# Order of sums, reciprocals and projections in a wide attention, a compact layout of its last pair's sums, and an earlier issue of loads by GpSimd

## The chip, the cores and the metric

The kernel runs on 8 cores of one Trainium2 chip (two dies, cores 0 to 3 and 4 to 7). Each core works on one sequence of the batch, 512 tokens of 128 features, with no exchange between the cores. The metric is the device time in microseconds of the slowest core, the median over runs.

## The reference

Eight residual blocks in a row, each on the layer norm of x:

```
x = x + patch_attention(norm(x))      # 16 heads of 8, within patches of 128 tokens
x = x + product_key_ffn(norm(x))
x = x + wide_attention(norm(x))       # 16 heads of 64, over the 512 tokens
x = x + product_key_ffn(norm(x))
x = x + attention(norm(x))            # 16 heads of 8
x = x + linear_ffn(norm(x))
x = x + attention(norm(x))
x = x + linear_ffn(norm(x))

wide_attention:
    q, k, v = x @ kernel[0], x @ kernel[1], x @ kernel[2]     # per head
    attn = softmax(q k^T / (64 * 64 * 16))
    out  = concat_heads(attn @ v) @ WO
```

## The kernel before

Each block is a stage. A stage gives every engine its own program, a list of instructions with waits on semaphores, and the engines run through their lists side by side. The order in each list is written by hand.

**The wide attention** (`wide_attention`) works through 8 pairs of heads. A pair's work is spread over several steps, and each step has four quarters, `u` = 0 to 3. In step `s`:

- TensorE, in each quarter: the scores for the exponentials of pair s (`scores_for_exp`, L1689, eight matmuls), the scores for the maxima of pair s+1, in the last quarter of s+2 (`scores_for_max`, L1665), and the product of pair s-1's exponentials with the values (`weigh_values`, L1706). In quarter 0 follows the query projection of pair s+2, in quarter 1 the sums of pair s-1 (`add_sums`, L1720) and then the key projection of pair s+2 (`projection`, L1652). In quarter 2 the maxima of pair s+1 are transposed (`turn_maxima`, L1671), which needs all four. In quarter 3 a part of the values is made in the first steps.
- VectorE: in each quarter the maxima over the scores (`maxima`, L1552); in quarters 0 and 1 the second, small part of the projections (`second_part`, L1547: the bank less what ScalarE has copied); in quarter 2 the copy of the transposed maxima (`max_row`, L1560); in quarters 1 and 2 the reciprocals of the sums of pair s-1, half of them each (`invert_sums`, L1568); in quarter 3 the multiplication by them (`normalise`, L1574).
- ScalarE: the exponentials (L1520) and the first parts of the projections (L1507).
- GpSimd: adds up the exponentials of a head over the four key tiles (L1493, L1496), so that `add_sums` has one tile to sum over partitions instead of four.
- SyncE: copies the transposed maxima into `max_rows`, where the exponentials' scores take them off in a matmul.

`add_sums` multiplies by a 128x64 tile of ones, so the sum over the keys lands on all 64 partitions of a head, for 512 queries. For the last pair `add_last_sums` (L1733) does this in three goes (n = 0, 1, 2), the first with the partial sums and the others with the exponentials of the last key tiles themselves. The tail then alternates, for each of four token tiles, a reciprocal, a multiplication and, on TensorE, the output product (`project_out`, L1744), and adds to x (`add_out`, L1580) in two halves. After `add_last_sums(2)` TensorE still has the last `weigh_values`, pair 6's output product and pair 7's.

**The first stage** (`narrow_attention` with `start`) loads x and its own weights by SyncE's queue (L1814, L153 to L159, then weights of the second stage). GpSimd sets constants, helps the norm (L764), waits for the output bias, adds it to x (L354), and after that calls `prefetch`, which is `load_later`: 15 loads of weights of the second and fifth stage (L828 to L830, L153 to L159). SyncE copies the transposed maxima of each step into `q_rows` (L342); the scores for the exponentials wait for that.

Of the kernel before, what the change touches and what calls it, by code (L numbers as in the profile page):

```python
# [15 lines left out]
ALU = mybir.AluOpType  # L16
# [202 lines left out]
def narrow_attention(program, stage, weights, spread, local, start=None, prefetch=None):  # L219
# [51 lines left out]
    with ctx:  # L271
# [72 lines left out]
        @s.gpsimd  # L344
        def _(pool):
            if start is not None:
                start.set_constants(pool)
            norms.pool_part(pool)
            if start is not None:
                spread.set_values(pool)  # L350

            pool.wait_ge(bias_ready, 1)
            pool.wait_ge(xn_done, TILES)
            pool.tensor_tensor(x[:], x[:], bias[:].unsqueeze(1).to_broadcast([P, TILES, P]),  # L354
                               ALU.add).then_inc(bias_added, 1)
            if prefetch is not None:
                prefetch(pool)

        @s.scalar
        def _(act):  # L360
# [998 lines left out]
def wide_attention(program, stage, weights):  # L1359
# [14 lines left out]
    with ctx:  # L1374
# [13 lines left out]
        probs = s.sb("probs", [P, 2, 2, TILES, SEQ])  # L1388
        part_sums = s.sb("part_sums", [P, 2, 2, SEQ])
        rsum = s.sb("rsum", [P, SEQ])  # L1390
        normed = s.sb("normed", [P, PAIRS, SEQ])

        ps_max = program.banks[:, 0:2 * SEQ]
# [4 lines left out]
        ps_sums = s.ps()  # L1398

        ps_y = (ps_proj["q"], ps_proj["k"])  # L1400
        ps_turned = ps_heads_max[0]
        ps_last_pv, ps_last_sums = ps_heads_max
        first_banks = {("q", 0): ps_exp[0], ("k", 0): ps_exp[1], ("q", 1): ps_proj["k"], ("k", 1): ps_pv}
# [25 lines left out]
        sums_full = s.sem("sums_full")  # L1429
        rsum_done = s.sem("rsum_done")  # L1430
        normed_done = s.sem("normed_done")
        y_full = s.sem("y_full")

        def tile(t):
# [14 lines left out]
        def value_at(step, u):  # L1449

            if step == 0:
                return u if u >= 2 else None
            return FIRST_V + step - 1 if u == 3 and step <= FIRST_V else None
# [49 lines left out]
        @s.scalar  # L1503
        def _(act):
            def first_part(n, pair):
                act.wait_ge(proj_full[n], pair + 1)
                act.activation(part_a[n][:, pair % SLOTS, :], bank_of(n, pair), ACT.Copy).then_inc(a_done[n], 1)  # L1507

            def copy_v(n):
                c = V_ORDER[n]  # L1510
                act.wait_ge(v_full, n + 1)
                act.activation(v[:, c // 2, SEQ * (c % 2):SEQ * (c % 2 + 1)], v_bank(n), ACT.Copy).then_inc(v_done, 1)

            def exponential(pair, kt, h):
                act.wait_ge(exp_full, 2 * (pair * TILES + kt) + h + 1)
                if kt == 0 and h == 0 and pair >= 2:

                    act.wait_ge(pv_full, pair - 1)
                    act.wait_ge(part_done, 2 * (pair - 1))
                act.activation(probs[:, pair % 2, h, kt, :], ps_exp[h], ACT.Exp, scale=SCALE).then_inc(exp_done, 1)  # L1520

            act.wait_ge(weights.loaded, 16 * weights.LOADS)
            for n in "qk":
                act.activation(parts[n][:, 0], weights.whole[n][:], ACT.Copy).then_inc(w_a_done, 1)
            act.wait_ge(xnT_full, 1)
            act.activation(xnT_part[:, 0, :], ps_proj["q"], ACT.Copy).then_inc(xa_done, 1)
            first_part("q", 0)
            first_part("k", 0)
            act.activation(parts["v"][:, 0], weights.whole["v"][:], ACT.Copy).then_inc(w_a_done, 1)
            first_part("q", 1)  # L1530
            first_part("k", 1)
            copy_v(0)
            copy_v(1)
            for step in range(PAIRS):
                for u in range(TILES):
                    exponential(step, u, 0)
                    exponential(step, u, 1)
                    if u < 2 and step + 2 < PAIRS:
                        first_part("qk"[u], step + 2)
                    if value_at(step, u) is not None:  # L1540
                        copy_v(value_at(step, u))

        @s.vector
        def _(dve):
# [15 lines left out]
                dve.tensor_copy(maxT[:, pair % 2, :], ps_turned[0:2 * TILES, 0:P]).then_inc(maxT_done, 1)  # L1560

            def invert_sums(pair, tiles):
                bank = ps_last_sums if pair == LAST else ps_sums
                columns = slice(P * tiles.start, P * tiles.stop)
                dve.wait_ge(sums_full, pair + 1)
                if pair:
                    dve.wait_ge(normed_done, TILES * pair)
                dve.reciprocal(rsum[:, columns], bank[:, columns]).then_inc(rsum_done, tiles.stop - tiles.start)  # L1568

            def normalise(pair, tiles):  # L1570
                columns = slice(P * tiles.start, P * tiles.stop)
                dve.wait_ge(pv_full, pair + 1)
                dve.wait_ge(rsum_done, TILES * pair + tiles.stop)
                dve.tensor_tensor(normed[:, pair, columns], pv_bank(pair)[:, columns], rsum[:, columns], ALU.mult)\  # L1574
                    .then_inc(normed_done, tiles.stop - tiles.start)

            def add_out(half):
# [27 lines left out]
            for step in range(PAIRS):  # L1605
                for u in range(TILES):
                    if max_unit_at(step, u) is not None:
                        maxima(*max_unit_at(step, u))
                    if u < 2 and step + 2 < PAIRS:
                        second_part("qk"[u], step + 2)  # L1610
                    if u == 2 and step + 1 < PAIRS:
                        max_row(step + 1)
                    if u in (1, 2) and step:
                        invert_sums(step - 1, slice(2 * (u - 1), 2 * u))
                    if u == 3 and step:
                        normalise(step - 1, slice(0, TILES))
            for t in range(TILES):
                invert_sums(LAST, slice(t, t + 1))
                normalise(LAST, slice(t, t + 1))
                if t == 2:  # L1620
                    add_out(0)
            add_out(1)

        @s.tensor
        def _(pe):
# [98 lines left out]
            def add_last_sums(n):  # L1724
# [5 lines left out]
                    pe.wait_ge(exp_done, 2 * (TILES * LAST + n + 2))  # L1730
                for h in range(2):
                    source = part_sums[:, LAST % 2, h, :] if n == 0 else probs[:, LAST % 2, h, n + 1, :]
                    last = pe.matmul(ps_last_sums[rows(h), :], ones[:], source, start=(n == 0), stop=(n == 2))  # L1733
                if n == 2:
                    last.then_inc(sums_full, 1)

            def project_out(pair, tiles):
                if pair == 0:
# [1 line left out]
                    pe.wait_ge(b_done["k"], PAIRS)  # L1740
                    pe.wait_ge(v_done, 2 * FIRST_V)
                for t in tiles:
                    pe.wait_ge(normed_done, TILES * pair + (t + 1 if pair == LAST else TILES))
                    last = pe.matmul(ps_y[t // 2][:, tile(t % 2)], normed[:, pair, tile(t)], wo[:, pair, :],  # L1744
                                     start=(pair == 0 and t % 2 == 0),
                                     stop=(pair == LAST and t % 2 == 1))
# [26 lines left out]
            for step in range(PAIRS):  # L1773
                for u in range(TILES):
# [6 lines left out]
                        turn_maxima(step + 1)  # L1781
                    if step == LAST and u:
                        weigh_values(LAST, u - 1)
                    if u == 1 and step:
                        add_sums(step - 1)
                    if step == LAST and u == 3:
                        add_last_sums(0)
# [8 lines left out]
                        project_out(4 + u, range(TILES))  # L1796
            add_last_sums(2)
            weigh_values(LAST, 3)
            project_out(PAIRS - 2, range(TILES))
            project_out(LAST, range(TILES))  # L1800

# [123 lines left out]
```

## Time and profile before

| | us |
|---|---|
| median of 3 runs (485.60 to 490.13) | 487.84 |
| the profiled execution | 487.89 |
| its span on the slowest core, 6 | 486.1 |
| spans of the eight cores | 479.1 to 486.1 |
| TensorE busy in the span | 425.3 (87%) |
| VectorE busy | 297.8 (61%) |
| ScalarE busy | 222.4 (46%) |
| GpSimd busy | 89.5 (18%) |

The profile gives each instruction's start and duration on each engine, and for the time in which an engine was idle, what ended it. The chain of work that ended last is followed back from the last instruction: each step goes to what released it, or to the instruction before it on its engine. "issue" in it is time for which the profile shows no wait. PEclk is the share of TensorE's full clock that was granted. A matmul of 32-bit floats leaves two records in the trace, one of the rounded type (fp32r) one. In the slowest core's span the wide attention lies between about 110 and 262 us.

### The profile page before, as it was taken

To read this page: it belongs to the slowest core of one execution; us is meant where nothing else is said; L and a number is where in the kernel's file an instruction comes from. 1 tells how busy PE (TensorE), PEld (TensorE's weight loads), DVE (VectorE), ACT (ScalarE), POOL (GpSimd) and SP (SyncE) were. 2 spreads that over 40 slices of the span, in tenths; PEclk is the share of its full clock that TensorE was granted. 3 is DMA by queue.
4 is the path that set the end of the run, shared out by engine and by line. 5 is a ranking of instruction groups with operands and counts; after the bars stand their busy time and mean duration, and the time that the engine had idled before them with its cause. 6 is when DMAs were issued, how large, how long until landed. Compare 5 with 4: busy or idle time off the path is not lost.

```text
span 486.1 us, 6191 instructions; the slowest of 8 cores (479.1 to 486.1 us)
## 1 busy us (share of the span) xinstructions
PE 425.3 (87%) x2194; PEld 230.4 (47%) x2194; DVE 297.8 (61%) x676; ACT 222.4 (46%) x416; POOL 89.5 (18%) x91
## 2 busy tenths in 40 slices
PE   6688698996788998898997978999999869999984
PEld 3465435993453444344543358854433245443332
DVE  3551379666657556646436896758897054889803
ACT  2354358443353433342220593355777415577740
POOL 3800100004065444445421000010000021000001
PEclk8755997887788888888997979995599997559998
DMA  4510340000000000000002100000000000000000
GB/s 102 103 20 3 72 102 0 2 1 0 0 2 0 0 2 1 2 0 2 0 1 56 20 1 1 1 0 1 3 1 2 1 1 0 1 2 3 1 1 22
DMA packets 14382, 6.50 MB, mean 13 GB/s; under 512 B 9008, under 2 KB 13744, under 8 KB 14352
## 3 DMA queue, kind: packets, MB, share of 16 engines
q1 hardware_dynamic: 13680, 4.66, 4.3%
q0 software_dynamic: 672, 1.45, 1.5%
q8 instruction: 18, 0.29, 0.2%
q14 instruction: 12, 0.10, 0.1%
HBM read 5.71 MB, written 0.26 MB: 12 GB/s over the span
## 4 chain that ended last, share of the span: by engine, by line
PE 68%; DVE 17%; ACT 5%; issue 5%; DMA 2%; POOL 1%; DVEq 0%; ACTq 0%; SPq 0%; POOLq 0%
PE banks L597 11%; PE banks L1689 7%; PE banks L664 7%; PE banks L1706 6%; PE banks L1143 4%; PE banks L545 4%; PE banks L1652 3%; DVE wide_rowmax L1552 3%; PE banks L1154 3%; DVE ffn_pair L943 2%; PE banks L673 2%; PE banks L640 2%; PE banks L604 2%; DVE ffn_top L1023 2%; PE banks L1665 2%
## 5 line engine op out<-in xcount | busy, mean ns | idle before, releaser
L464 DVE TENSOR_REDUCE attn_rowmax<-banks 128x1 f32<-128x512 f32 x128 | 81.4, 681 | 16.1 <-PE banks L597 15.7
L409 ACT ACTIVATE attn_probs<-banks 128x512 f32<-128x512 f32 x128 | 67.8, 602 | 25.2 <-PE banks L604 25.0
L597 PE MATMUL banks<-attn_k_rows,attn_q_rows 64*128 64x512 f32 x128 | 63.6, 583 | 0.4 <-DVE attn_rowmax L464 0.4
L764 POOL TENSOR_TENSOR norm_rstd<-norm_var_eps,power 128x4 f32<-128x4 f32 x8 | 9.1, 1140 | 292.8 <-DVE norm_var_eps L757 292.8
L604 PE MATMUL banks<-attn_q_rows,attn_k_rows 64*128 64x512 f32 x128 | 59.5, 544 | 0.9 <-ACT attn_probs L409 0.9
L1520 ACT ACTIVATE wide_probs<-banks 128x512 f32<-128x512 f32 x64 | 34.7, 595 | 53.1 <-PE banks L1689 53.1
L1552 DVE TENSOR_REDUCE wide_rowmax<-banks 128x2 f32<-128x1024 f32 x32 | 38.5, 1203 | 19.8 <-PE banks L1665 19.7
L597 PEld LDWEIGHTS banks<-attn_k_rows,attn_q_rows 64*128 64x128 f32 x128 | 26.8, 240 | 34.6 <-issue 23.8
L1496 POOL TENSOR_TENSOR wide_part_sums<-wide_part_sums,wide_probs 128x512 f32<-128x512 f32 x28 | 35.0, 1270 | 26.0 <-ACT wide_probs L1520 26.0
L1706 PE MATMUL banks<-wide_probs,wide_v 128*64 128x512 f32 x128 | 37.9, 681 | 0.0
L1568 DVE RECIPROCAL wide_rsum<-banks 128x256 f32<-128x256 f32 (+1 forms) x18 | 28.1, 1564 | 10.9 <-PE banks L1720 8.2
L664 PE MATMUL banks<-attn_probs,spread_v_one 128*32 128x512 f32 x256 | 34.5, 629 | 0.0
L604 PEld LDWEIGHTS banks<-attn_q_rows,attn_k_rows 64*128 64x128 f32 x128 | 25.1, 220 | 8.4 <-issue 5.0
L1493 POOL TENSOR_TENSOR wide_part_sums<-wide_probs 128x512 f32<-128x512 f32 x16 | 20.0, 1270 | 43.5 <-ACT wide_probs L1520 43.5
L1143 PE MATMUL banks<-ffn_diag,ffn_gate 128*128 128x128 f32 x192 | 25.0, 292 | 0.0
L1143 PEld LDWEIGHTS banks<-ffn_diag,ffn_gate 128*128 128x128 f32 x192 | 24.2, 207 | 0.1
L988 ACT ACTIVATE ffn_gate<-ffn_pair,ffn_neg_best 128x512 f32<-128x512 f32 x32 | 20.4, 707 | 7.6 <-PE banks L1148 7.6
L1048 DVE SCALAR_TENSOR_TENSOR ffn_gate<-ffn_pair,ffn_best,ffn_gate 128x512 f32<-128x512 f32 x32 | 21.9, 741 | 0.0
L732 PE MATMUL banks<-ident 128*128 128x512 f32 x30 | 18.7, 746 | 3.7 <-POOL ident L1821 1.5
L1689 PE MATMUL banks<-wide_q_a,wide_k_a 64*128 64x512 f32 x64 | 17.5, 542 | 1.1 <-DMA wide_max_rows<-wide_maxT 1.1
L943 DVE TENSOR_TENSOR ffn_pair<-ffn_sim 128x2048 f32<-128x2048 f32 x8 | 18.3, 2283 | 0.0
L460 DVE TENSOR_REDUCE patch_rowmax<-banks 128x4 f32<-128x512 f32 x16 | 10.8, 681 | 9.6 <-PE banks L596 9.6
(249 smaller groups left out, 715.4 us busy)
## 6 DMA issues: line engine op xcount, KB each, us to landing
wide_w_q_whole<-in_L_attn_b_kernel_dram SPq DMA_DIRECT2D x1, 512.0 KB, 4.9
wide_w_k_whole<-in_L_attn_b_kernel_dram SPq DMA_DIRECT2D x1, 512.0 KB, 6.5
wide_w_v_whole<-in_L_attn_b_kernel_dram SPq DMA_DIRECT2D x1, 512.0 KB, 7.9
wide_w_wo<-in_L_attn_b_WO_dram SPq DMA_DIRECT2D x2, 256.0 KB, 6.2
lin_w_w<-in_L_ffn_W_dram SPq DMA_DIRECT2D x2, 256.0 KB, 3.0
attn_q_rows<-attn_maxT SPq DMA_DIRECT2D x32, 2.0 KB
x<-in_L_attn_a_x_dram SPq DMA_DIRECT2D x1, 256.0 KB, 2.6
ffn_w_wq<-in_L_ffn_Wq_dram SPq DMA_DIRECT2D x1, 256.0 KB, 4.4
```

The source lines that it names most:

```text
L409: act.activation(probs[:, slot, first:first + SEQ], ps_exp[(UNITS * step + unit) % 3], ACT.Exp, scale=D ** -0.5).then_inc(exp_done, 1)
L464: dve.tensor_reduce(rowmax[:, step % 2, u:u + 1], bank, AX.X, ALU.max).then_inc(max_done, 1)
L597: return pe.matmul(bank, q[:, tile(unit)], k, start=True, stop=True)
L604: return pe.matmul(bank, k[:, tile(unit)], q, start=True, stop=True)
L664: last = pe.matmul(pv_banks[group][32 * j:32 * (j + 1), :], lhs, probs[:, slot, SEQ * kt:SEQ * (kt + 1)], start=(kt == 0), stop=(kt == TIL ...
L1143: pe.matmul(ps_gate[b][:, P * c:P * (c + 1)], gate[:, b, h, P * c:P * (c + 1)], diag[:, b, h, :], start=(h == 0 and c == 0), stop=False)
L1496: last = pool.tensor_tensor(part, part, p[:, kt, :], ALU.add)
L1520: act.activation(probs[:, pair % 2, h, kt, :], ps_exp[h], ACT.Exp, scale=SCALE).then_inc(exp_done, 1)
L1552: dve.tensor_reduce(rowmax[:, pair % 2, :, t], ps_max.rearrange("p (h k) -> p h k", h=2), AX.X, ALU.max).then_inc(max_done, 1)
L1568: dve.reciprocal(rsum[:, columns], bank[:, columns]).then_inc(rsum_done, tiles.stop - tiles.start)
L1689: last = pe.matmul(ps_exp[h], left, right, start=(n == 0), stop=(n == 3))
L1706: last = pe.matmul(pv_bank(pair)[rows(h), :], v[:, kt, D * head:D * (head + 1)], probs[:, pair % 2, h, kt, :], start=(kt == 0), stop=(kt = ...
```

## The change

Three edits, two of them in the wide attention.

1. In steps 1 to 7 `add_sums` is called in quarter 0 instead of 1, ahead of the query projection. VectorE takes `max_row` and `invert_sums` before `second_part` in a quarter, not after it.
2. For the last pair the sums are laid out with one column for each head and token tile: the exponentials are the weights, and one column of ones moves, which makes 8 matmuls in each of the three goes. One reciprocal of 128x8 inverts them. `spread_last` brings the inverses back onto 64 partitions by matmuls with the identity, with the inverse repeated over 64 columns as weights. ScalarE copies these two halves, VectorE multiplies in two halves, and the two additions to x come last.
3. In the first stage GpSimd calls `prefetch` before the wait for the bias and the addition, not after.

```diff
@@ narrow_attention, GpSimd
+            if prefetch is not None:
+                prefetch(pool)
             pool.wait_ge(bias_ready, 1)
             pool.wait_ge(xn_done, TILES)
             pool.tensor_tensor(x[:], x[:], bias[:].unsqueeze(1).to_broadcast([P, TILES, P]),
                                ALU.add).then_inc(bias_added, 1)
-            if prefetch is not None:
-                prefetch(pool)
@@ wide_attention
+        rsum_last = s.sb("rsum_last", [P, 2 * TILES])
+        ps_spread = (ps_sums, ps_exp[0])
@@ ScalarE, after the steps
+            for half in range(2):
+                act.wait_ge(spread_full, half + 1)
+                if half == 0:
+                    act.wait_ge(normed_done, TILES * LAST)
+                act.activation(rsum[:, 2 * P * half:2 * P * (half + 1)], ps_spread[half][:, 0:2 * P], ACT.Copy)\
+                    .then_inc(spread_done, 1)
@@ VectorE, the steps and the tail
                     if max_unit_at(step, u) is not None:
                         maxima(*max_unit_at(step, u))
-                    if u < 2 and step + 2 < PAIRS:
-                        second_part("qk"[u], step + 2)
                     if u == 2 and step + 1 < PAIRS:
                         max_row(step + 1)
                     if u in (1, 2) and step:
                         invert_sums(step - 1, slice(2 * (u - 1), 2 * u))
+                    if u < 2 and step + 2 < PAIRS:
+                        second_part("qk"[u], step + 2)
                     if u == 3 and step:
                         normalise(step - 1, slice(0, TILES))
-            for t in range(TILES):
-                invert_sums(LAST, slice(t, t + 1))
-                normalise(LAST, slice(t, t + 1))
-                if t == 2:
-                    add_out(0)
-            add_out(1)
+            dve.wait_ge(sums_full, PAIRS)
+            dve.reciprocal(rsum_last[:], ps_last_sums[:, 0:2 * TILES]).then_inc(rsum_last_done, 1)
+            for half in range(2):
+                columns = slice(2 * P * half, 2 * P * (half + 1))
+                dve.wait_ge(pv_full, PAIRS)
+                dve.wait_ge(spread_done, half + 1)
+                dve.tensor_tensor(normed[:, LAST, columns], ps_last_pv[:, columns], rsum[:, columns], ALU.mult)\
+                    .then_inc(normed_done, 2)
+            for half in range(2):
+                add_out(half)
@@ TensorE, add_last_sums
-                    last = pe.matmul(ps_last_sums[rows(h), :], ones[:], source, start=(n == 0), stop=(n == 2))
+                    for t in range(TILES):
+                        column = 2 * t + h
+                        last = pe.matmul(ps_last_sums[:, column:column + 1], source[:, tile(t)], ones[:, 0:1],
+                                         start=(n == 0 and column == 0), stop=(n == 2 and column == 2 * TILES - 1))
@@ TensorE, new
+            def spread_last(half):
+                if half == 0:
+                    pe.wait_ge(rsum_last_done, 1)
+                    pe.wait_ge(rsum_done, TILES * LAST)
+                    pe.wait_ge(exp_done, 2 * TILES * PAIRS)
+                for t in range(2):
+                    for h in range(2):
+                        column = 2 * (2 * half + t) + h
+                        last = pe.matmul(ps_spread[half][rows(h), tile(t)],
+                                         rsum_last[:, column:column + 1].to_broadcast([P, D]), ident[:],
+                                         start=True, stop=True)
+                last.then_inc(spread_full, 1)
@@ TensorE, project_out
-                    pe.wait_ge(normed_done, TILES * pair + (t + 1 if pair == LAST else TILES))
+                    pe.wait_ge(normed_done, TILES * pair + (2 * (t // 2 + 1) if pair == LAST else TILES))
@@ TensorE, the steps and the tail
-                    if u == 1 and step:
+                    if u == 0 and step:
                         add_sums(step - 1)
...
             add_last_sums(2)
             weigh_values(LAST, 3)
+            spread_last(0)
+            spread_last(1)
             project_out(PAIRS - 2, range(TILES))
             project_out(LAST, range(TILES))
```

## Rows read from the trace of the kernel before

**Rows 1.** Spans and mean granted clock of the cores

```profile
core 4: 484.4 us, clock 0.847
core 6: 486.1 us, clock 0.827
```

**Rows 2.** Chain that ended last, core 6, one step (start, us, what)

```profile
181.07 1.05 PE banks L1720 x4
...
184.73 1.33 issue
```

**Rows 3.** VectorE, core 6, order of time, same step (start, us, instruction, idle before)

```profile
179.90 1.23 DVE L1552 TENSOR_REDUCE wide_rowmax<-banks 128x2 f32<-128x1024 f32 x1 [0.22 <-PE banks L1665]
183.79 0.69 DVE L1547 TENSOR_TENSOR wide_k_b<-banks,wide_k_a 128x512 fp32r<-128x512 f32 x1 [2.67 <-ACT wide_k_a L1507]
184.40 1.75 DVE L1568 RECIPROCAL wide_rsum<-banks 128x256 f32<-128x256 f32 x1
186.06 1.16 DVE L1552 TENSOR_REDUCE wide_rowmax<-banks 128x2 f32<-128x1024 f32 x1
```

**Rows 4.** TensorE's transpositions: one of core 6, then two of core 4

```profile
170.53 0.30 PE L1671 MATMUL banks<-ident,wide_rowmax 128*8 128x128 f32 x1 [1.42 <-DVE wide_rowmax L1552]
...
187.01 0.27 PE L1671 MATMUL banks<-ident,wide_rowmax 128*8 128x128 f32 x1 [1.77 <-DVE wide_rowmax L1552]
...
202.12 0.27 PE L1671 MATMUL banks<-ident,wide_rowmax 128*8 128x128 f32 x1 [1.79 <-DVE wide_rowmax L1552]
```

**Rows 5.** Windows (us; PE, PEld, DVE, ACT, POOL busy; PEclk), core 4, core 6

```profile
154.00:171.00 17.00, 15.21 (x74) 6.79 (x76) 10.64 (x12) 6.14 (x11) 7.50 (x6) 0.90 0.00 0
...
154.00:171.00 17.00, 15.59 (x73) 7.19 (x74) 10.32 (x11) 6.13 (x11) 7.57 (x7) 0.81 0.00 0
```

**Rows 6.** GpSimd, core 6, order of time, last partial sums of a pair

```profile
172.81 2.51 POOL L1496 TENSOR_TENSOR wide_part_sums<-wide_part_sums,wide_probs 128x512 f32<-128x512 f32 x2 [1.97 <-ACT wide_probs L1520]
```

**Rows 7.** Chain that ended last, core 6, tail of the wide attention

```profile
253.00 2.60 PE banks L1733 x12
...
261.92 0.43 DVE x L1580
```

**Rows 8.** Chain that ended last, core 6, two groups of short matmuls

```profile
49.34 1.02 PE banks L661 x24
...
245.93 1.09 PE banks L1744 x8
```

**Rows 9.** Weight loads and matmuls by line, core 6 (ns min/median/max)

```profile
L1744 PEld LDWEIGHTS banks<-wide_w_wo,wide_normed x48: 186/192/272, 234.5 to 261.2; 128*128 128x128 f32 x48
L1744 PE MATMUL banks<-wide_w_wo,wide_normed x48: 275/275/457, 234.6 to 261.4; 128*128 128x128 f32 x48
...
L1671 PEld LDWEIGHTS banks<-ident,wide_rowmax x8: 83/83/83, 125.7 to 234.5; 128*8 128x8 f32 x8
```

**Rows 10.** ScalarE, core 6, order of time, two copies of 128x256

```profile
8.32 0.85 ACT L368 ACTIVATE patch_xnT<-banks 128x256 f32<-128x256 f32 x2 [4.24 <-PE banks L524]
```

**Rows 11.** Chain that ended last, core 6, copies of maxima, first and wide stage

```profile
19.84 5.09 DMA patch_q_rows<-patch_maxT
...
126.44 1.58 DMA wide_max_rows<-wide_maxT
```

**Rows 12.** TensorE, core 6, order of time, first stage

```profile
13.13 0.38 PE L550 MATMUL banks<-patch_w_raw,patch_w_bv 128*128 128x128 f32 x2
...
25.12 0.44 PE L596 MATMUL banks<-patch_k_rows,patch_q_rows 32*128 32x128 f32 x1 [3.93 <-DMA patch_q_rows<-patch_maxT]
```

**Rows 13.** GpSimd, core 6, first stage: the addition, and the last of 15 loads

```profile
14.22 1.26 POOL L354 TENSOR_TENSOR x<-x,patch_bias 128x512 f32<-128x512 f32 x1 [6.22 <-DVE patch_bias L446]
...
23.93 0.54 POOL L159 DMA_DIRECT2D attn_w_bo<-in_L_attn_a_bo_dram  x1
```

**Rows 14.** Page, span of core 6 in 40 slices of 12.15 us, tenths

```profile
PE   6688698996788998898997978999999869999984
...
PEclk8755997887788888888997979995599997559998
```

More of the change, by code:

```diff
@@ L1431, in wide_attention @@
         normed_done = s.sem("normed_done")
+        rsum_last_done = s.sem("rsum_last_done")
+        spread_full = s.sem("spread_full")
+        spread_done = s.sem("spread_done")
         y_full = s.sem("y_full")
@@ L1562, in invert_sums @@
             def invert_sums(pair, tiles):
-                bank = ps_last_sums if pair == LAST else ps_sums
                 columns = slice(P * tiles.start, P * tiles.stop)
@@ L1567, in invert_sums @@
                     dve.wait_ge(normed_done, TILES * pair)
-                dve.reciprocal(rsum[:, columns], bank[:, columns]).then_inc(rsum_done, tiles.stop - tiles.start)
+                dve.reciprocal(rsum[:, columns], ps_sums[:, columns]).then_inc(rsum_done, tiles.stop - tiles.start)
             def normalise(pair, tiles):
@@ L1573, in normalise @@
                 dve.wait_ge(rsum_done, TILES * pair + tiles.stop)
-                dve.tensor_tensor(normed[:, pair, columns], pv_bank(pair)[:, columns], rsum[:, columns], ALU.mult)\
+                dve.tensor_tensor(normed[:, pair, columns], ps_pv[:, columns], rsum[:, columns], ALU.mult)\
                     .then_inc(normed_done, tiles.stop - tiles.start)
```

## The prediction

> **What bounds the kernel now.** I first read the spans and clocks of the cores. The slowest, core 6, takes 486.1 us and sets the time. Core 4, whose clock is higher, is 1.7 us behind it, so both have to be followed [rows 1]. The profiled execution counts 487.89 us, 1.8 us more than the span; the median of the three runs is 487.84 us, so sums against this execution can be read against the median as they stand.
>
> Next I read the chain that ended last, inside the wide attention. One step (one pair of heads) of core 6 is TensorE nearly all the way, but after the projection of the keys, which follows the sums' matmuls, the chain leaves it and holds 1.33 us called "issue" [rows 2]. VectorE's own order of time explains that: the reciprocal of the sums, 1.75 us, stands between the subtraction and the last of the four maxima [rows 3]. TensorE's transposition of the maxima waits for these, idle for 1.42 us on core 6 and 1.8 us on core 4 [rows 4]. This happens in steps 1 to 5, five times, where a projection and a reciprocal meet in the second quarter of the step. Step 0 has no reciprocal, steps 6 and 7 have no projection.
>
> The windows show what else the idle time does. Core 6 is granted 0.81 of the clock throughout; core 4 changes between its two levels, 1.2 and 2.4 GHz, and averages 0.90 over a step of about 17 us [rows 5]. Between the two turns of core 4 in [rows 4] its step took 15.11 us, with no loss to the clock in between.
>
> In the tail of the stage the last sums end at 255.60 (253.00 and 2.60), the last addition to x at 262.35 [rows 7]. In the first stage, the chain holds one copy of maxima of 5.09 us [rows 11], for which TensorE idles 3.93 us [rows 12], while GpSimd issues the later weights' loads [rows 13].
>
> **The change part by part.** *Order in steps 1 to 5.* The sums' matmuls move from the second quarter to the first, at the same cost (1.05 us on core 6), so TensorE's total in a step stays. VectorE then inverts before it subtracts. On core 6, worked out on the step of [rows 3]: the third maximum can start 1.05 later than now, at 180.95, and ends at 182.2; reciprocal to 183.85, subtraction to 184.5, last maximum 184.65 to 185.85. TensorE's own work up to the transposition ends 1.42 us before 187.28, which is 185.86. So the idle 1.42 us falls to some 0.05: 1.37 by 5 steps is **6.85 us**. What could be late next: the partial sums that the moved matmuls read are there at 175.3, and the matmuls come at about 177.3, a margin of 2 us [rows 6] (about 1 us in steps 6 and 7, which are shorter); if that cover were gone, TensorE would wait for the shortfall in each step. The copied maxima keep all of the last quarter, as now. The query projection comes 1.05 us later, and so do its copy on ScalarE and its reader.
>
> On core 4, at full clock, TensorE needs less, and VectorE's chain (1.23, 1.75, 0.69, 1.16 us) ends about 0.5 us after it: 1.25 us of 1.8 goes, 6.2 us in five steps, and a step takes 13.9 us. If its stretches at the lower level go with the idle time, 0.10 of 17 us, 1.7, comes back in each of three or four steps, 6 us more.
>
> A rule of the Trainium skill speaks against this part: "TensorE: Matmul & The Clock Gate", in Part 1 on the peak-current limiter, has a whole die held at 13/16 of the clock once three of its cores run dense matmuls. By that rule a denser TensorE would put every core at core 6's step, 16.75 less 1.37 or 15.4 us, where I reckon 13.9 for core 4. The trace agrees in the level (0.81) but not in the extent: core 4 of the same die averaged 0.90.
>
> *Last pair's sums.* Now 12 records (each of these float matmuls leaves two) with 512 moving columns take 2.60 us. After: 24 matmuls with 128 weight columns and one moving column, so 48 records, and no row has that form. Upper row: a record with as many weights and 128 moving columns costs 1.09/8 = 0.136 us [rows 8]. Lower row: loading 128 weight columns took 192 ns against 83 for 8 columns, so the columns alone are 0.109 us [rows 9]. A record with 32 weight columns, 1.02/24 = 0.043 us, is the far low end, and a record that paid its whole duration of 275 ns the far high end. I take 0.125, nearer the upper row: 6.0 us, which is 3.4 more, in a stretch where TensorE has no idle time to absorb it (near bounds 5.2 to 6.5, far 2.1 to 13.2).
>
> *Inverse and spreading.* Four reciprocals that alternated with multiplications are gone; one of 128x8 hides under the last product with the values (4 records of 2.60/12, 0.87 us). Then 16 records spread it (64 weight columns, between 0.043 and 0.136; I take 0.09, 1.4 us; ends 0.7 and 2.2). ScalarE's two copies of 128x256, 0.43 us each [rows 10], and VectorE's multiplications (0.43, as the addition of this shape) run while TensorE does pair 6's output product, 1.09; without that cover they would add 1 us. From the end of the sums: 0.87 + 1.4 + 1.09 + 1.09 (pair 7) + 0.1 of hops + 0.43 = 5.0 us, where it is 262.35 - 255.60 = 6.75 now: 1.8 less. With both parts the tail is **1.6 us longer**; near bounds 0.1 to 2.9. TensorE is denser here, so its clock may stay up further into the next stage; I count nothing for it.
>
> *First stage.* GpSimd now adds the bias at 14.22 and issues fifteen loads until 24.5 [rows 13]. Moved ahead, they take the same 9 us from about 8.0 to 17.1; then comes the addition, until 18.4, which nobody needs before the stage ends at 55 us: free. They pass nothing of SyncE's queue but meet its first loads; the output weights and their bias are read at 13.13 [rows 12], and each us by which these slid past that would count. At 19.84, when the copy of the maxima starts, only the last small loads are under way. With nothing beside it a copy of the same size took 1.58 us, so at most 5.09 - 1.58 = 3.5 us goes. I take **2.9**; lower end 1 if most of the delay stays. The clock is at half from about 24 to 49 us, with TensorE mostly busy [rows 14]; I count nothing for it.
>
> Sum for core 6: 487.89 - 6.85 + 1.6 - 2.9 = 479.7; I say **479.5 us**.
>
> **The rivals.**
> 1. *Forecast, 0.48:* a core at 0.81 sets the end, 476 to 483 us.
> 2. *No core is held at 0.81, and the low stretches go with the idle time, 0.22:* core 4, 486.2 with the 1.8 us around it, less 12.2, less 2.9, plus 1.6, is 472.7 us. For it: core 4's step between its two turns. Against: core 6 had 0.81 all through.
> 3. *All cores at 0.81 in this stage, 0.08:* that is the page's rule as a mechanism; core 4 saves about 3 us there and core 6 still ends last, 479.5.
> 4. *The single-column matmuls or the wait give the gain back, 0.17:* at 0.275 us a record the sums cost 13.2 and the spreading 4.4, the tail is 11.8 longer, total 489.9. At 0.2 us it is about 485. Or VectorE's wait moves to another maximum and half of 6.85 goes: 483.
> 5. *Other sign, 0.05:* the 0.81 level holds on to the end, in the attention of 326 to 480 us, because more cores are dense. Work bound by TensorE at full clock then takes 1/0.81, 23% more: with 100 us of such work 23 more, about 503 us. It passes the gain from 36 us of such work on, and is slower by 1% from 57. Against it: the two slices from 231 to 255 us had TensorE at nine tenths and a clock of nine tenths or more [rows 14].
>
> **How the numbers follow.** A measurement here tells about 1% from no change. Cases 1, 2 and 3 lie below 483, and of 4 a part: faster 0.83. Within 1% (483 to 492.7) lie the rest of 4 and a part of 5: 0.13. Slower: 0.04. The range 470 to 485.5 holds cases 1 to 3 and the milder half of 4; the forecast's own is 476 to 483.
>
> **What would show it.** Right: in steps 1 to 5 the transposition has under 0.3 us of idle time at 0.81 (some 0.5 at full clock), with steps of 15.4 us (13.9); 48 records of sums in 5.2 to 6.5 us; the first stage's copy of maxima under 3 us. Wrong: TensorE waiting for partial sums or for copied maxima instead, single-column records over 0.14 us, a first stage that waits for its bias, or a lower granted clock on cores that ran at the upper level before.

## The result, and the profile after

The changed kernel takes 475.31 us (median of four runs, 474.09 to 479.52) where the kernel before takes 487.76 beside it: a ratio of 0.973, 95% interval 0.967 to 0.978, or 12.5 us less. The profiled execution counts 474.34 us and its slowest core is now core 1. (Ratios and their intervals, here and below, leave out executions in which a die was held at a lower clock; the medians beside them don't, so the two need not match.)

Spans and mean granted clock of the cores, changed kernel:

```profile
core 1: 472.6 us, clock 0.860
core 2: 468.7 us, clock 0.876
...
core 6: 468.1 us, clock 0.879
core 7: 466.4 us, clock 0.879
```

Against [rows 1] core 6 has come down by 18 us and its clock is no longer below the others. The page's slices of core 1:

```profile
PE   5898787986889999999998798999999689999984
...
PEclk8755599997699999999979989975999858569998
```

In [rows 14] the slices of the wide attention's steps change between 8 and 9 for TensorE and are 8 for the clock; here both are 9 from the thirteenth slice to the twentieth. The window of core 1 that covers the steps says the same, and its turns of the maxima give the steps (columns as in [rows 5] and [rows 4]):

```profile
138.00:220.00 82.00, 79.62 (x435) 38.19 (x433) 58.55 (x57) 35.18 (x64) 45.72 (x37) 1.00 0.01 1
```

```profile
150.12 0.27 PE L1685 MATMUL banks<-ident,wide_rowmax 128*8 128x128 f32 x1 [0.39 <-DVE wide_rowmax L1563]
163.82 0.27 PE L1685 MATMUL banks<-ident,wide_rowmax 128*8 128x128 f32 x1 [0.38 <-DVE wide_rowmax L1563]
177.52 0.27 PE L1685 MATMUL banks<-ident,wide_rowmax 128*8 128x128 f32 x1 [0.38 <-DVE wide_rowmax L1563]
```

Steps of 13.70 us and 0.38 us of idle time before the turn, at full clock; on all eight cores the steps are 13.6 to 13.7 us and the idle time 0.37 to 0.40. VectorE's order of time around the second turn answers to [rows 3]:

```profile
159.20 1.23 DVE L1563 TENSOR_REDUCE wide_rowmax<-banks 128x2 f32<-128x1024 f32 x1
160.34 1.75 DVE L1578 RECIPROCAL wide_rsum<-banks 128x256 f32<-128x256 f32 x1
162.01 0.63 DVE L1558 TENSOR_TENSOR wide_k_b<-banks,wide_k_a 128x512 fp32r<-128x512 f32 x1
162.55 1.22 DVE L1563 TENSOR_REDUCE wide_rowmax<-banks 128x2 f32<-128x1024 f32 x1
```

The reciprocal now stands where VectorE had waited for ScalarE's copy of the keys, and the four instructions follow each other without a gap. The last maximum ends at 163.77, the turn starts at 163.82: at full clock it is VectorE's own work that the turn waits for now.

The tail, in the chain that ended last on core 1, against [rows 7]:

```profile
236.76 6.06 PE banks L1749 x48
242.82 1.90 PE banks L1720 x4
244.73 1.71 PE banks L1763 x16
246.43 2.43 PE banks L1775 x12
248.96 0.40 DVE x L1590
249.41 0.42 DVE x L1590
```

From the start of the last sums to the end of the last addition it is 13.07 us (236.76 to 249.83) where it was 9.35 (253.00 to 262.35). The same product of four matmuls that takes 1.01 us elsewhere takes 1.90 behind the 48 records. The windows of core 1 show what the clock did:

```profile
232.00:236.00 4.00, 4.00 (x22) 1.47 (x22) 0.00 (x0) 2.09 (x4) 0.00 (x0) 1.00 0.02 4
236.00:240.00 4.00, 4.00 (x34) 3.31 (x30) 0.69 (x1) 0.01 (x1) 0.00 (x0) 1.00 0.00 0
240.00:244.00 4.00, 4.00 (x24) 3.26 (x26) 0.21 (x1) 0.00 (x0) 0.00 (x0) 0.68 0.00 0
244.00:248.00 4.00, 4.00 (x25) 3.16 (x22) 0.85 (x2) 0.77 (x2) 0.00 (x0) 0.50 0.00 0
```

TensorE is busy 4.00 us of 4.00 in each, and yet the granted clock (last but two) goes from 1.00, 2.4 GHz, to 0.50, 1.2 GHz, while the single-column matmuls run. TensorE's order of time splits the 48 records into the first go and the other two:

```profile
236.69 1.95 PE L1749 MATMUL banks<-wide_ones,wide_part_sums 128*128 128x1 f32 x16
238.50 4.32 PE L1749 MATMUL banks<-wide_ones,wide_probs 128*128 128x1 f32 x32
```

The first 16, all at full clock, start 1.81 us before the others (238.50 less 236.69), which is 0.113 us a record. The last records on core 0, where the clock had fallen earlier, ran at 1.2 GHz and took 0.19 us each.

The first stage on core 1, the chain's copy of maxima and GpSimd's order of time, against [rows 11] and [rows 13]:

```profile
20.77 1.93 DMA patch_q_rows<-patch_maxT
```

```profile
17.46 0.54 POOL L159 DMA_DIRECT2D attn_w_bo<-in_L_attn_a_bo_dram  x1
18.01 1.27 POOL L356 TENSOR_TENSOR x<-x,patch_bias 128x512 f32<-128x512 f32 x1
```

Core 1 of before had 4.99 us for this copy.

By stage, from one norm to the next (its reciprocal root on GpSimd, L764), medians over the eight cores; "tail" is from the turn of the maxima in step 5, the last step that has a projection, to the next norm. It includes steps 6 and 7 and belongs to the wide stage:

| us | first | second | wide | its tail |
|---|---|---|---|---|
| before | 52.6 | 50.2 | 153.3 | 43.3 |
| changed | 51.0 | 50.5 | 143.5 | 46.2 |

So the wide stage gives 9.8 us and the first 1.6. From the slowest core of before, 6, to the slowest of the changed kernel, 1, the span is 13.5 us shorter: 10.5 in the wide stage, 2.1 in the second (core 6 was at 0.81 there) and 1.0 in all that lies behind the wide one. Up to the end of the first stage these two cores are level: core 1's stage is 1.0 us shorter, but its first norm came 1.1 us later. The span of the median core fell by 16.9 us, and 3.3 of that lie in the stages behind the wide one, in which no edit was made and where cores of one kernel differ by almost 4 us a stage. So the 12.5 us are no exact sum of the parts.

### The profile page after: what moved, and what is told of

The parts are those of the page before. It is cut to its first block, busy times and chain, and to the rows that moved or that the text cites. A ratio compares the mean times of both kernels' runs of the same rounds, so it can differ in the third digit from the quotient of the medians.

```text
span 472.6 us, 6288 instructions; the slowest of 8 cores (466.3 to 472.6 us)
## 1 busy us (share of the span) xinstructions
PE 419.1 (89%) x2246; PEld 233.6 (49%) x2246; DVE 293.4 (62%) x671; ACT 223.2 (47%) x418; POOL 89.8 (19%) x91
## 4 chain that ended last, share of the span: by engine, by line
PE 68%; DVE 18%; issue 5%; ACT 5%; DMA 2%; POOL 1%; DVEq 0%; ACTq 0%; SPq 0%; POOLq 0%
PE banks L597 10%; PE banks L664 7%; PE banks L1703 7%; PE banks L1720 5%; PE banks L1143 4%; PE banks L545 3%; PE banks L1666 3%; PE banks L1154 2%; PE banks L673 2%; DVE wide_rowmax L1563 2%; PE banks L1775 2%; DVE wide_rsum L1578 2%; DVE ffn_pair L943 2%; DVE ffn_top L1023 2%; PE banks L1651 2%
## 5 line engine op out<-in xcount | busy, mean ns | idle before, releaser
L764 POOL TENSOR_TENSOR norm_rstd<-norm_var_eps,power 128x4 f32<-128x4 f32 x8 | 9.1, 1140 | 295.7 <-DVE norm_var_eps L757 295.7
L597 PE MATMUL banks<-attn_k_rows,attn_q_rows 64*128 64x512 f32 x128 | 61.5, 564 | 0.8 <-DVE attn_rowmax L464 0.8
L597 PEld LDWEIGHTS banks<-attn_k_rows,attn_q_rows 64*128 64x128 f32 x128 | 25.8, 230 | 33.7 <-issue 22.5
L1720 PE MATMUL banks<-wide_probs,wide_v 128*64 128x512 f32 x128 | 34.8, 630 | 0.0
L1498 POOL TENSOR_TENSOR wide_part_sums<-wide_probs 128x512 f32<-128x512 f32 x16 | 20.2, 1284 | 46.2 <-ACT wide_probs L1525 46.2
L1578 DVE RECIPROCAL wide_rsum<-banks 128x256 f32<-128x256 f32 x14 | 24.3, 1739 | 3.4 <-PE banks L1734 3.4
L1143 PE MATMUL banks<-ffn_diag,ffn_gate 128*128 128x128 f32 x192 | 23.0, 277 | 0.0
L1143 PEld LDWEIGHTS banks<-ffn_diag,ffn_gate 128*128 128x128 f32 x192 | 22.1, 192 | 0.2
L1703 PE MATMUL banks<-wide_q_a,wide_k_a 64*128 64x512 f32 x64 | 16.3, 505 | 1.3 <-DMA wide_max_rows<-wide_maxT 1.1
L477 DVE RECIPROCAL attn_rsum<-banks 128x16 f32<-128x16 f32 x8 | 2.0, 246 | 23.2 <-PE banks L673 23.2
```

What stands on the lines that cost most here:

```text
L597: return pe.matmul(bank, q[:, tile(unit)], k, start=True, stop=True)
L1143: pe.matmul(ps_gate[b][:, P * c:P * (c + 1)], gate[:, b, h, P * c:P * (c + 1)], diag[:, b, h, :], start=(h == 0 and c == 0), stop=False)
L1578: dve.reciprocal(rsum[:, columns], ps_sums[:, columns]).then_inc(rsum_done, tiles.stop - tiles.start)
L1703: last = pe.matmul(ps_exp[h], left, right, start=(n == 0), stop=(n == 3))
L1720: last = pe.matmul(pv_bank(pair)[rows(h), :], v[:, kt, D * head:D * (head + 1)], probs[:, pair % 2, h, kt, :], start=(kt == 0), stop=(kt = ...
```

## The experiments

The theory after the result: VectorE's order alone takes the idle time, and with it the low stretches, out of the steps; the compact sums lose by the granted clock, not by the price of a record; the loads give what the copy of the maxima loses. Rivals were: the moved sums of TensorE have a part in the steps; the compact sums cost by their weights alone; the three edits depend on each other. The chip of the first four runs was slower and less even than the one of the result (the kernel before took 498.2 us there), so I read the traces stage by stage beside the times.

**One part at a time.** Edit 1 alone:

> Only the order in steps 1 to 5 (sums in quarter 0, reciprocals ahead of the second parts). Theory A (the prediction's, with what the changed kernel showed): idle time before the transposition falls from 1.8 to about 0.5 us at full clock, and the stretches at the lower level in these steps go with it; steps of 13.7 us instead of 15.1 to 16.7, so 10 to 12 us less than before, about 476.5 us. Rival B: the gain at these steps is only the idle time itself, 5 x 1.3 = 6.5 us, and the higher clock in the changed kernel came from elsewhere; about 481 us, with low stretches still in the steps.

Measured: 481.4 us (469.8 to 487.6) against 498.2 (492.3 to 506.2), ratio 0.953 (0.938 to 0.968), from two executions of each kernel. The trace, of the execution of 469.8 us, has steps of 13.7 us with 0.38 of idle time and no low stretch in them on all cores, the wide stage 139.8 us, its tail 42.6. That is theory A. Against before the wide stage gives 13.5 us, 3.7 more than it does in the changed kernel.

Edit 2 alone:

> Only the compact sums of the last pair and their spreading, all else as before. Theory A: the tail from the first of the last sums to the last addition takes 13.1 us where it took 9.35, since 48 records of one column cost 6.1 us and the clock falls to its lower level during them; so about 3 to 4 us slower than before, about 491 us. Rival B: in the changed kernel the fall of the clock there was a matter of where the tail came in time; then it does not fall here on all cores, and the tail is 1.6 us longer, about 489.5 us.

Measured: 498.7 against 498.2, ratio 1.013 (0.999 to 1.027), which doesn't tell it from no change. The trace does: the tail is 46.0 to 46.2 us on seven cores (49.3 on the other), and on all eight the clock falls to half before the sums have ended, so rival B is out. The chain of core 4:

```profile
250.07 6.33 PE banks L1749 x48
256.39 1.90 PE banks L1720 x4
258.30 1.71 PE banks L1763 x16
260.00 2.16 PE banks L1775 x12
```

It is the tail of the changed kernel, by the medians 2.8 us longer than the 43.3 of before, and 3.5 longer than the 42.6 of e1. In this trace all four cores of the second die were at 0.81 in much of the fifth stage, which took them 81.9 to 84.6 us where the other four have 75.5 to 77.9.

Edit 3 alone (the first hunk of the diff):

> Only the loads ahead of the addition in the first stage. Theory A: the first copy of the maxima takes about 1.9 us instead of 3.4 to 5.3, TensorE goes on 3 us earlier, and the whole is 3 us shorter, about 485 us. Rival B: the clock's low stretch of this stage (half clock from about 20 to 50 us) lasts as long in either case and swallows the gain by ending later in the work; under 1 us in all, about 487 us.

Measured: 497.4 against 498.2, ratio 0.997 (0.980 to 1.013): not told apart by its time. The trace shows the part: the chain's first copy of the maxima on core 0, where core 0 of before has 4.67 us,

```profile
20.99 1.74 DMA patch_q_rows<-patch_maxT
```

and TensorE's idle time ahead of the matmuls that wait for it, 2.3 to 4.2 us on the cores of before, is at most 1.3 here. The first stage is 50.9 us, against 52.6 before and 53.6 and 53.3 in e1 and e2. The steps are as before.

**Edits 1 and 3, with the old tail:**

> The changed kernel without its compact sums: the order of the steps and the loads, and the last pair's tail as before. Theory A: faster than the changed kernel by the 3 to 4 us that its tail is longer, so about 472 us. Rival B: the tail before the change has idle times of TensorE that lower the clock at the start of the next stage, which costs what the compact sums cost; equal to the changed kernel, about 475 us.

Measured: 481.3 us (472.1 to 483.5) against 498.2. Its lowest execution is theory A's number; in the three others two or more cores had a mean clock of 0.84 or less, so the median is no fair comparison. In the profiled one (483.5 us) the first stage takes 50.5 us, the wide stage 140.0, the tail 42.6: the two parts add up. Two cores, 2 and 3, were held at 0.81 through the second stage and the steps. Core 2's window over the steps, and two of its turns:

```profile
138.00:230.00 92.00, 90.57 (x426) 42.33 (x426) 58.78 (x57) 35.70 (x65) 45.67 (x37) 0.82 0.01 1
```

```profile
169.09 0.30 PE L1671 MATMUL banks<-ident,wide_rowmax 128*8 128x128 f32 x1
184.54 0.29 PE L1671 MATMUL banks<-ident,wide_rowmax 128*8 128x128 f32 x1
```

That is the forecast's own case: a step of 15.45 us with 0.11 us of idle time, where it had been 16.75 with 1.42.

Once more on another chip, beside the changed kernel:

> Order of the steps and loads as changed, last pair as before, beside the changed kernel on one chip. Theory A: 42.6 us from the last turn to the next norm against 46.2, so about 3.6 us (0.8%) faster than the changed kernel. Rival B: the clock's stretches in the later stages fall otherwise and eat the difference; equal within 1 us.

Measured: 481.8 us (479.7 to 488.9) against 494.4. Its first stage is 50.7 us, its wide one 139.8, the tail 42.6: 3.6 us better than the changed kernel up to there. Yet its time is 5 us above the changed kernel's 476.4 of that chip. The loss lies for the most part in the fifth stage, an attention: 82.6 to 84.8 us on cores 2, 3, 6 and 7, and 75.5 to 77.9 on the others. The windows of core 2 and then core 0 in it:

```profile
340.00:360.00 20.00, 19.27 (x109) 6.96 (x108) 16.91 (x34) 13.37 (x26) 0.00 (x0) 0.81 0.01 1
```

```profile
340.00:360.00 20.00, 19.14 (x120) 6.78 (x122) 10.72 (x23) 14.89 (x29) 0.00 (x0) 1.00 0.01 1
```

Cores 6 and 7 of e4 have the same (82.7 and 82.9 us). So has e2, whose steps are those of before, and e1 and e5, which have the new order, haven't: in the traces no edit goes with it. The executions don't settle it: on the chip of e11 some cores had a low mean clock in all four of its executions, in two of five of the changed kernel's and in four of seven of before's. Whether the old tail has a part in that stays open. It makes these kernels' times unfit to say what the compact layout is worth; the tails say it.

**Which half of edit 1.** VectorE's order alone, TensorE's as before:

> Only VectorE's order (reciprocals ahead of the second parts); TensorE's sums stay in quarter 1, loads and last pair as before. Theory A: what costs the time is the place of the reciprocal between the subtraction and the last maximum; the sums of quarter 1 end just before the keys' first part is there, so the reciprocal fits in between. Idle time before the transposition 0.5 to 0.8 us at full clock, steps of 13.7 to 14.0 us, no low stretches in them. Rival B: the sums come too late in quarter 1, the reciprocal waits for them and delays the subtraction; idle over 1.2 us, steps of 14.5 us and more.

TensorE's alone:

> Only TensorE's order (sums in quarter 0); VectorE as before, loads and last pair as before. Theory A: nothing is gained, since VectorE still takes the reciprocal after the subtraction, whose time is set by the keys' projection; idle 1.8 us at full clock, steps of 15.1 to 16.7 us with stretches at the lower level, as before. Rival B: early sums are what counts; steps under 14.5 us.

```diff
@@ e5: VectorE; e6 leaves this as before
-                    if u < 2 and step + 2 < PAIRS:
-                        second_part("qk"[u], step + 2)
                     if u in (1, 2) and step:
                         invert_sums(step - 1, slice(2 * (u - 1), 2 * u))
+                    if u < 2 and step + 2 < PAIRS:
+                        second_part("qk"[u], step + 2)
@@ e6: TensorE; e5 leaves this as before
-                    if u == 1 and step:
+                    if u == 0 and step:
                         add_sums(step - 1)
```

Measured in one run each, beside 489.8 us for before: 474.3 and 486.6. Turns of core 4, first of e5, then of e6:

```profile
166.21 0.27 PE L1671 MATMUL banks<-ident,wide_rowmax 128*8 128x128 f32 x1 [0.32 <-DVE wide_rowmax L1552]
179.82 0.27 PE L1671 MATMUL banks<-ident,wide_rowmax 128*8 128x128 f32 x1 [0.33 <-DVE wide_rowmax L1552]
```

```profile
169.91 0.27 PE L1671 MATMUL banks<-ident,wide_rowmax 128*8 128x128 f32 x1 [1.77 <-DVE wide_rowmax L1552]
186.54 0.27 PE L1671 MATMUL banks<-ident,wide_rowmax 128*8 128x128 f32 x1 [1.80 <-DVE wide_rowmax L1552]
```

e5 has the whole gain (steps of 13.6 us, 0.33 idle, the wide stage 139.6), e6 none (16.6, 1.8, 153.0). VectorE of e6 and of e5 in the second quarter, core 4:

```profile
166.42 0.69 DVE L1547 TENSOR_TENSOR wide_k_b<-banks,wide_k_a 128x512 fp32r<-128x512 f32 x1 [1.30 <-ACT wide_k_a L1507]
167.02 1.75 DVE L1568 RECIPROCAL wide_rsum<-banks 128x256 f32<-128x256 f32 x1
```

```profile
162.72 1.76 DVE L1568 RECIPROCAL wide_rsum<-banks 128x256 f32<-128x256 f32 x1 [0.70 <-PE banks L1720]
164.39 0.63 DVE L1547 TENSOR_TENSOR wide_k_b<-banks,wide_k_a 128x512 fp32r<-128x512 f32 x1
```

In e6 the sums are ready and the reciprocal still stands behind the subtraction, which waits for ScalarE. In e5 the reciprocal goes first and waits 0.70 us for the sums of quarter 1, but those come early enough. So moving the sums buys nothing here. Both are single runs, but each of their eight cores shows it in all five steps.

**The compact sums with more columns.** The changed kernel with 64 columns of ones moving instead of one, so each sum stands in 64 columns, of which the reciprocal reads every 64th. The number of matmuls and their weights stay:

```diff
-                        last = pe.matmul(ps_last_sums[:, column:column + 1], source[:, tile(t)], ones[:, 0:1],
+                        last = pe.matmul(ps_last_sums[:, D * column:D * (column + 1)], source[:, tile(t)], ones[:],
```

> The changed kernel, with 64 columns of ones moving in each matmul of the last pair's sums instead of one (the result stands 64 times side by side; the reciprocal reads every 64th). Same 48 loads of 128 weight columns. Theory A: the weight loads set the price, and the clock fell because these matmuls streamed almost nothing; so still about 0.125 us a record and 6.1 us in all, but the clock stays at its upper level to the end of the stage, and from the last turn of the steps to the next stage's norm it takes 44 us instead of 46.2. Rival B: the clock falls there whatever is streamed, 46.2 us again. Rival C: 64 moving columns add to the price (0.16 us a record), 47 us or more.

Measured: 473.1 us against 489.8, ratio 0.968 (0.962 to 0.974). Chain and windows of core 2:

```profile
235.72 5.50 PE banks L1749 x48
241.22 1.01 PE banks L1720 x4
242.23 0.88 PE banks L1763 x16
243.11 1.55 PE banks L1775 x12
```

```profile
234.00:238.00 4.00, 4.00 (x29) 2.64 (x26) 0.69 (x1) 0.97 (x2) 0.00 (x0) 1.00 0.00 0
238.00:242.00 4.00, 4.00 (x33) 3.43 (x34) 0.21 (x1) 0.00 (x0) 0.00 (x0) 1.00 0.00 0
242.00:246.00 4.00, 3.33 (x35) 2.93 (x32) 2.07 (x7) 0.77 (x2) 0.00 (x0) 1.00 0.00 0
```

With 64 times the columns the same 48 records are shorter (5.50 us on all eight cores, where the changed kernel has 5.77 to 6.81), and what follows takes half: the clock stays at its upper level. The tail is 43.0 us. Theory A holds, with a tail 1 us shorter than it said. This isolates the clock's share of the compact layout: 3.2 of the 3.6 us by which it is longer than the old one. The other 0.4 is what the layout costs at full clock.

**Two goes instead of three.** GpSimd adds the third key tile of the last pair to the partial sums too, so that only the fourth is left for `add_last_sums`: once with the old layout and edits 1 and 3 (e8), once on top of e7 (e10).

```diff
-                for kt in range(1, TILES if pair < LAST else 2):
+                for kt in range(1, TILES if pair < LAST else TILES - 1):
...
-                        add_last_sums(1)
```

> Order of the steps and loads as changed, the last pair's sums in the old layout but in two goes: GpSimd adds the third key tile's exponentials as well, which is over about 1 us before TensorE comes to the sums. Theory A: TensorE saves one go, 0.87 us, on the path; the last turn of the steps to the next norm takes 41.7 us instead of 42.6. Rival B: GpSimd is late or its additions slow VectorE; no gain or a loss of up to 1 us.

> The changed kernel with 64 moving columns in the last pair's sums, and in two goes, GpSimd adding the third key tile as well. Theory A: 16 of 48 records go, at the 0.115 us that they cost at the upper clock level 1.8 us, so 41.2 us from the last turn of the steps to the next norm, 5 us less than the changed kernel and 0.4 less than the old layout in two goes (41.6). Rival B: with a shorter stretch the reciprocal or ScalarE's copies come onto the path; 42 us, no better than the old layout.

Measured: e8 469.6 us, ratio 0.962 (0.955 to 0.969); e10 468.0 us, ratio 0.959 (0.955 to 0.962). The tails are 41.5 and 41.3 us. The last sums of e8 (core 2) and of e10 (core 7):

```profile
234.72 1.74 PE banks L1733 x8
```

```profile
236.52 3.72 PE banks L1749 x32
```

The goes are worth 1.1 us in the old layout (42.6 to 41.5) and 1.7 in the wide one (43.0 to 41.3). The two layouts end level, and e8 and e10 ran on different chips, so e10's median isn't shown to be better than e8's. The changed kernel gave, on the chip of e10 and e11:

> The changed kernel as it is, beside the other versions on one chip. Theory A (the sums' clock): 46.2 us from the last turn of the steps to the next norm, 11 to 13 us faster than before. Rival B: the first comparison overstated the gain, under 2%.

476.4 us against 494.4, ratio 0.973 (0.965 to 0.981), as in the first comparison. First stage 50.9, wide stage 143.4, tail 46.2 on five cores and 44.6 on the three where the clock rose again earlier. So e10, at 468.0 us, is 8.4 us faster than the changed kernel beside it, of which the tails (46.2 and 41.3) account for 4.9.

## Why the prediction was right, and where it was wrong

The time, 475.3, lies in the range (470 to 485.5) and on the predicted side, 4.2 us below the number. It lies between the forecast's own range, 476 to 483, and rival 2's 472.7, and of these two the profiled execution is rival 2: no core at 0.81 in the wide attention and no low stretches in its steps. That the number came out so near is in part luck, as two misses stood against each other: the order gave 13.5 us where 6.85 were reckoned, and the tail took back 3.6 where 1.6 were.

*Order.* Right in mechanism and size. At 0.81 the idle 1.42 us was to fall to 0.05 and the step to 15.4: it measured 0.11 and 15.45 (e4). At full clock 0.5 us was to be left of 1.8, with steps of 13.9: 0.38 and 13.70. The low stretches went with the idle time: 6 more us in rival 2, and the steps of 16.6 (e6) became 13.7, of which 1.4 is idle time and 1.5 clock. The choice that failed is "a core at 0.81 sets the end" as the likeliest case: that level came and went between executions of one kernel, on cores 6 and 7 of before, 2 and 3 of e4, and on none in the changed one's profile. Nothing in the trace of before could tell that, and one execution is not enough to make a state of a core the base of the sum.

*What the prediction took as one.* It read the order part as both moves together, with a margin of 2 us for partial sums. No turn and no sum waited for GpSimd, but the margin was thinner than 2 us: in steps 2 to 5 it was 1.8 at 0.81 (e4, core 2) and 1.1 at full clock, and in steps 1 and 6 it was 0.3 at full clock. But the move of `add_sums`, after which "the third maximum can start 1.05 later than now", was not needed (e5). It could have been seen in the rows of before: the sums were done at 182.12 (181.07 and 1.05, [rows 2]), and a reciprocal of 1.75 us started then ends at 183.87, when the subtraction started anyway, 183.79 [rows 3]. The working had the reciprocal end at 183.85 with the move: the same.

*The last pair's sums.* 6.0 us was the term, and the slowest core's 6.06 meets it by luck: at full clock a record costs 0.113 to 0.115 us, 5.5 in all (e7), near the lower row (0.109), and the rest is the fall of the clock within the stretch. On the three cores where it fell earliest the sums took 6.6 to 6.8 us, over the near bound of 6.5. The step "5.0 us, where it is 262.35 - 255.60 = 6.75 now: 1.8 less" is the one that failed: behind the sums the changed kernel takes 7.0 us (242.82 to 249.83), not 5.0. At full clock its sum would not have been exceeded: 0.87, 1.4, 2.2 and 0.53 were predicted for the product, the spreading, the output products and the end, and e7 has 1.01, 0.88, 1.55 and 0.96, 4.4 in sum. (The spreading's records cost 0.055 us, not 0.09, and of the 16 records of output products only 12 lie ahead of the first addition.) In the changed kernel, at 1.2 GHz for the most part, the first three took 1.90, 1.71 and 2.43, and the clause that missed it is "TensorE is denser here, so its clock may stay up further into the next stage; I count nothing for it." The clock went the other way: it fell during the dense stretch. The tail was to be 1.6 us longer; it is 3.7 on the slowest cores' chains and 2.9 by the medians.

*First stage.* 2.9 us predicted, the copy of maxima under 3. The copy is 1.93 us. The stage is 51.0 where it was 52.6; over all kernels the old order gives 52.6 to 54.1 and the new 50.5 to 51.1, some 2.5 us between their middles. A small miss in the term, within its bounds (1 to 3.5). TensorE's idle time in the stage fell by 2.8 us on the median core, as forecast. Where the rest went isn't shown; on five cores of the changed kernel the clock stayed at half from about 19 to 60 us, where it had risen, at least for a while, at about 50 on seven of before's, and for the clock the term had counted nothing. The addition behind the loads cost nothing.

*The rivals.* Rival 3, the whole die at 0.81 under denser matmuls, didn't happen in the traces: all cores of the changed kernel show 1.00 through the steps, in both of its profiled executions. (One execution without a trace, of 501.6 us, had all four cores of a die at a mean clock of 0.76 to 0.79.) Rival 3 went by the Trainium skill's "TensorE: Matmul & The Clock Gate", Part 1, on the peak-current limiter. The traces agree with its level, but eight cores with TensorE busy 97% of the time were not held at it; as to its extent, 0.81 stood on two cores of a die while the other two ran at 1.00 (e4, both dies), and once, in e2's fifth stage, on all four. Rival 4 had the right place, the single-column matmuls, and the wrong mechanism: at full clock no record costs more than 0.12 us, and those of 0.19 and more ran at 1.2 GHz. Rival 5 has the right mechanism for some executions: 0.81 in the fifth stage, in e2, e4 and e11, at a price of some 6 us (83 against 77), not the 23 it was reckoned at; but not in the profile of the changed kernel, and in kernels of the old order too. In sum, for the median cores: 13.5 from the order, some 2.5 from the loads, less 3.6 for the compact layout, is 12.4. The 12.5 measured are those of the slowest core, so the agreement is closer than the parts warrant.

## What to carry to other kernels

When a helper engine has a long instruction that is ready and a short one that waits for a third engine, put the long one first; what it returns on TensorE can be twice its idle time, since gaps of 1.8 us in steps of 15 to 17 us came with stretches at 1.2 GHz. Price a new layout of matmuls by their weights, and then ask what the granted clock does while they run: a stretch without idle time was no protection where its matmuls moved one column each. Before a layout is made for its shorter dependent chain, try to shorten the work itself: leaving out one of three goes gained 1.1 us in the old layout, where the compact form lost 0.4 even at full clock.

## What was not expected of the hardware

TensorE's clock fell to 1.2 GHz in a stretch in which the profile has it busy 4.00 us of 4.00, while 48 records with 128 weight columns and one moving column ran; with 64 moving columns and everything else alike it stayed at 2.4 GHz on all eight cores. That the number of moving columns makes this difference here is shown; what lies behind it isn't.

A record with 128 weight columns costs 0.113 us at full clock with one moving column (the first 16 on core 1) and 0.115 with 64 (e7): up to 64 moving columns are free beside the weights. The Trainium skill's "TensorE: Matmul & The Clock Gate", Part 1 ("Wait — 56ns, not 53.3ns?"), gives some 25 ns as the least time from one small matmul to the next; these records, whose weights change each time, stay far above it.

The 0.81 level came in two places, in the second and wide stages (cores 6 and 7 of before, 0 and 1 of e3, 2 and 3 of e4) and from the fourth stage on into the seventh (e2, e4, e11), on two or all four cores of a die, in e11 on two of each. It comes and goes between executions of kernels with the same instructions, cost some 6 us in a fifth stage (83 against 77) and 11 in a wide one (150.5 on core 2 of e4 against 139.8), and no edit here was shown to bring it on or to take it away. What does stays open.
